# A language model tower: expert routing and scatter moved into the attention batches, expert items run in one sequence, shared runs ordered 2 and 6

## What was changed

The routing of batch b-1 is done inside batch b of `towers`: 12 small VectorE steps in unit 2, nine small matmuls and nine small VectorE steps in unit 3, and 16 scatters on GpSimd after unit 3, straight from the normalised rows in SBUF. Only the last batch is routed and scattered at the start of `experts`, from a reloaded copy. A running base carries the counts between batches, so the adds across 64 tiles and the reloads of rows go. Eight of the 32 zeroing pieces are issued in `prepare`, the others in units 0 to 7, three in each. The 40 expert items form one sequence. Two shared runs precede the experts and six follow, and the combining is spread over these six, 10 or 11 tiles in each of the first five; eight tiles are combined after the last. The ring of gathered rows has 8 places (7 before), and index and weight tiles are read in place instead of being copied.

```diff
+ZERO_PIECES, ZERO_FIRST, ZERO_UNITS = 32, 8, 8
...
+CHOOSE = [f"c{n}" for n in range(12)]
+PLACE = [f"p{n}" for n in range(9)]
+
+
+def zero_queue(sp, keep, piece):
+
+    sp.dma_start(keep["queue"].rearrange("(n p r) c -> n p r c", p=P, r=FILL // P)[piece],
+                 keep["zero"][:].unsqueeze(1).to_broadcast([P, FILL // P, C])).then_inc(keep["zeroed"].sem, 16)
+
+
+def choose(nc, keep, r, n):
+
+    tt, red = nc.vector.tensor_tensor, nc.vector.tensor_reduce
+    lg = keep["logits"][:, r * TILES * E:(r + 1) * TILES * E].rearrange("p (t e) -> p t e", e=E)
+    best = keep["best"][:, r * TILES:(r + 1) * TILES, :]
+    hot, equal, other, rank = keep["hot"], keep["equal"], keep["place"], keep["rank"]
+    wide = lambda x: x.unsqueeze(2).to_broadcast([P, TILES, E])
+    falling = keep["falling"][:].unsqueeze(1).to_broadcast([P, TILES, E])
+    k, step = divmod(n, 6)
+    if step == 0:
+        return red(best[:, :, k], (other[:] if k else lg), AX.X, ALU.max)
+    if step == 1:
+        return tt(equal[:], (other[:] if k else lg), wide(best[:, :, k]), ALU.is_equal)
+    if step == 2:
+        return tt(equal[:], equal[:], falling, ALU.mult)
+    if step == 3:
+        return red(rank[:], equal[:], AX.X, ALU.max)
+    if step == 4:
+        return tt(hot[k][:], equal[:], wide(rank[:]), ALU.is_equal)
+    if k == 0:
+        return nc.vector.scalar_tensor_tensor(out=other[:], in0=hot[0][:], scalar=MASKED, in1=lg, op0=ALU.mult, op1=ALU.add)
+    return tt(keep["sel"][:, 0:TILES * E].rearrange("p (t e) -> p t e", e=E), hot[0][:], hot[1][:], ALU.add)
+
+
+def place(nc, keep, r, n, counts):
+
+    tt = nc.vector.tensor_tensor
+    hot, equal, value = keep["hot"], keep["equal"], keep["place"]
+    slot = keep["slot"][:, r * TILES:(r + 1) * TILES, :]
+    wide = lambda x: x.unsqueeze(1).to_broadcast([P, TILES, E])
+    if n == 0:
+        return tt(value[:], counts[:, 0:TILES * E].rearrange("p (t e) -> p t e", e=E), wide(keep["base"][:]), ALU.add)
+    if n == 1:
+        return tt(keep["base"][:], counts[:, TILES * E:(TILES + 1) * E], keep["base"][:], ALU.add)
+    if n == 2:
+        return tt(equal[:], value[:], wide(keep["limit"][:]), ALU.is_ge)
+    if n == 3:
+        return nc.vector.scalar_tensor_tensor(out=value[:], in0=equal[:], scalar=float(E * CAP), in1=value[:],
+                                              op0=ALU.mult, op1=ALU.add)
+    if n in (4, 6):
+        return tt(equal[:], hot[(n - 4) // 2][:], value[:], ALU.mult)
+    if n in (5, 7):
+        return nc.vector.tensor_reduce(slot[:, :, (n - 5) // 2], equal[:], AX.X, ALU.add)
+    return nc.vector.tensor_copy(keep["scatter"][:, r * TILES:(r + 1) * TILES, :], slot)
+
+
+def count_tokens(pe, keep, out):
+
+    sel = keep["sel"]
+    pe.matmul(out, keep["before"][:], sel[:], start=True, stop=False)
+    for d in range(1, TILES + 1):
+        ins = pe.matmul(out[:, E * d:], keep["ones"][:], sel[:, 0:(TILES + 1 - d) * E], start=False, stop=d == TILES)
+    return ins
...
+            sp.wait_ge(zero_made, 1)
+            for piece in range(ZERO_FIRST):
+                zero_queue(sp, keep, piece)
...
-        y = x2
         yT = sb("yT", [P, KT, T])
+        y = yT[:].rearrange("p k t -> p (k t)").rearrange("p (t c) -> p t c", c=C)
...
-                sp.dma_start(keep["queue"].rearrange("(n p r) c -> n p r c", p=P, r=FILL // P)[u],
-                             zero[:].unsqueeze(1).to_broadcast([P, FILL // P, C])).then_inc(zeroed.sem, 16)
+                if u < ZERO_UNITS:
+                    each = (ZERO_PIECES - ZERO_FIRST) // ZERO_UNITS
+                    for piece in range(ZERO_FIRST + each * u, ZERO_FIRST + each * (u + 1)):
+                        zero_queue(sp, keep, piece)
...
-                        if s == TURN_STEP and p == 0 and left:
+                        if s == TURN_STEP and p == 0:
                             if left >= 2:
                                 pe.wait_ge(m_dve.sem, m_dve.by(f"m{TURN_AT - 3}", u + 2))
-                            max_turn(u + 1)
+                            if q == UB - 1 and not at_first(b):
+                                pe.wait_ge(route.sem, route.by(CHOOSE[-1], b - 1))
+                                count_tokens(pe, keep, counts).then_inc(counted.sem, 1)
+                            if left:
+                                max_turn(u + 1)
...
+            def back(b, more):
+                if at_first(b):
+                    return
+                if b == 1:
+                    alone(pool, zeroed.sem, zeroed.by(0), waited_pool)
+                alone(pool, b_norm.sem, b_norm.by("xn7", b - 1), waited_pool)
+                alone(pool, route.sem, route.by(PLACE[-1], b - 1), waited_pool)
+                for t in range(TILES):
+                    for n in range(TOPK):
+                        at = keep["scatter"][:, (b - 1) * TILES + t, n:n + 1]
+                        nc.gpsimd.indirect_dma_start(
+                            out=keep["queue"], out_offset=bass.IndirectOffsetOnAxis(ap=at, axis=0),
+                            in_=x2[:, t], in_offset=None, bounds_check=E * CAP - 1, oob_is_err=False,
+                        ).then_inc(scattered.sem, 16)
...
+                def choose_step(n):
+                    dve.wait_ge(*((route.sem, route.by(CHOOSE[n - 1], b - 1)) if n else (b_dve.sem, b_dve.by("gate", b - 1))))
+                    choose(nc, keep, b - 1, n).then_inc(route.sem, 1)
+
+                def place_step(n):
+                    dve.wait_ge(*((route.sem, route.by(PLACE[n - 1], b - 1)) if n else (counted.sem, counted.by("n", b - 1))))
+                    place(nc, keep, b - 1, n, counts).then_inc(route.sem, 1)
...
+                        if s == TURN_STEP and n == 1 and q == UB - 1 and not at_first(b):
+                            place_step(0)
+                            place_step(1)
...
+                    if not at_first(b):
+                        if q == UB - 2:
+                            choose_step(s)
+                        elif q == UB - 1 and s > TURN_STEP:
+                            place_step(s - TURN_STEP + 1)
...
-FIRST, SECOND = 5, 3
-RS, SRING = ALLT // (FIRST - 1), 4
-RING = 7
-RG = 2 * RING
-FULL, REST = divmod(ALLT, RG)
+FIRST, SECOND = 2, 6
+RING = 8
 AHEAD = 5
-ITEMS = 2 * QC
+ITEMS = E * QC
 MS, QT = SH // P, CH // P
+RUN = 2 * QT
 SPLIT_AT = (5, 7)
+PACE = 11
+DUE_END = [min(RUN * (FIRST + i), PACE * (i + 1) - 1) for i in range(SECOND)]
+DUE = [range(a, b) for a, b in zip([0] + DUE_END, DUE_END)]
...
+            for run in range(FIRST):
+                if run == 0:
+                    sp.wait_ge(scattered.sem, scattered.by(0))
+                    for x in range(2):
+                        load_rows(x)
...
+            pool.wait_ge(placed, 16)
+            pool.wait_ge(route.sem, route.by(PLACE[-1]))
+            for t in range(TILES):
+                for n in range(TOPK):
+                    nc.gpsimd.indirect_dma_start(
+                        out=keep["queue"],
+                        out_offset=bass.IndirectOffsetOnAxis(ap=keep["scatter"][:, late * TILES + t, n:n + 1], axis=0),
+                        in_=row[:, t], in_offset=None, bounds_check=E * CAP - 1, oob_is_err=False,
+                    ).then_inc(scattered.sem, 16)
+            for e in range(2):
+                split_weights(e)
+                split_down(e)
...
+            pool.wait_ge(weigh.sem, weigh.end())
             for x in range(2):
-                alone(pool, eo_stored[x].sem, eo_stored[x].before(E // 2), waited_pool)
-            gather(0, RG)
-            for i in range(1, FULL):
-                gather(i, RG)
-            gather(FULL, REST)
+                pool.wait_ge(eo_stored[x].sem, eo_stored[x].before(ITEMS // 2))
+            for t in range(ALLT):
+                k = t % RING
+                if t >= RING:
+                    pool.wait_ge(combined.sem, combined.by(f"{t - RING}"))
+                for n in range(TOPK):
+                    nc.gpsimd.indirect_dma_start(
+                        out=g_row[:, k, n], out_offset=None, in_=keep["expert_out"],
+                        in_offset=bass.IndirectOffsetOnAxis(ap=keep["gather"][:, t, n:n + 1], axis=0),
+                    ).then_inc(gathered[k].sem, 16)
...
+            pe.wait_ge(route.sem, route.by(CHOOSE[-1]))
+            count_tokens(pe, keep, counts).then_inc(counted, 1)
...
+            turn(0)
+            for x in range(ITEMS):
+                if x % QC == 0:
+                    pe.wait_ge(we_split.sem, we_split.by(f"low{x // QC}"))
+                pe.wait_ge(e_act.sem, e_act.by(f"t{x}_1"))
+                pe.wait_ge(e_dve.sem, e_dve.by(f"t{x}_1"))
+                gate_up(x, 0)
+                if x + 1 < ITEMS:
+                    turn(x + 1)
+                if x:
+                    down(x - 1)
+                    pe.wait_ge(e_dve.sem, e_dve.by(f"m{x - 1}_1"))
+                gate_up(x, 1)
+            down(ITEMS - 1)
+            pe.wait_ge(e_act.sem, e_act.end())
```

(214 more changed lines are left out.)

511 lines of the change are left out of this document (130 added, 381 removed).

## The computation

```python
h = embed[hashed_ids] @ proj_w.T * scale                       # 8 x 1024 x 256
h = h + attention(layernorm(h))
x = layernorm(h).reshape(8192, 256)
logits = x @ gate_w.T                                          # 8192 x 8
scores = softmax(logits)
topk_w, topk_idx = top_k(scores, 2)
topk_w = topk_w / (topk_w.sum(-1) + 1e-20)
pos = cumsum(one_hot(topk_idx.reshape(-1), 8), axis=0) - 1     # place in the expert's queue
keep = pos_of_token < 2560
comb = scatter_add(topk_w * keep)                              # 8192 x 8
y = sum_e comb[:, e] * ((silu(x @ we_gate[e].T) * (x @ we_up[e].T)) @ we_down[e].T)
sh = (silu(x @ ws_gate.T) * (x @ ws_up.T)) @ ws_down.T
out = h + y + sh
```

## Where the time went without the edit

| | |
|---|---|
| time, median of 3 runs | 2364.91 us (2361.86 to 2365.64) |
| the profiled execution | 2367.3 us, span 2365.5 us |
| TensorE matmul busy | 2067.4 us, 87% |
| VectorE / ScalarE / GpSimd busy | 1429.1 / 1059.8 / 846.3 us |
| 128 scatters on GpSimd (L1533) | 1000 ns each, 58.0 us idle before them in all |
| 128 gathers on GpSimd (L1555) | 1012 ns each, 136.5 us idle before them in all |
| VectorE `TENSOR_REDUCE` mx<-sm (L1097, attention) | 741.3 us in 1216 instructions |

### One profiled run, no edit

The page is one execution under the profiler, slowest core; times in us unless marked ns, Lnnn a source line. Parts: engine busy times, 40 slices in busy tenths (PEclk is TensorE's granted clock), DMA queues, the critical chain, the costliest instruction groups (busy, mean ns, idle before and its releaser), DMA issues. The chain is left out here.

```text
span 2365.5 us, 34764 instructions
## 1 busy us (share of the span) xinstructions
PE 2067.4 (87%) x13253; PEld 1335.5 (56%) x13253; DVE 1429.1 (60%) x2745; ACT 1059.8 (45%) x1556; POOL 846.3 (36%) x1119
## 2 busy tenths in 40 slices
PE   4689999999999999999999999569968998999890
PEld 4435454464563463464464443448757887888680
DVE  3386777677777768777767782272214454544463
ACT  1306746647647646646646656321113343433110
POOL 2404235245245235334333223236760100000777
PEclk9759999999999999999999999779988999999895
DMA  3335425525525524524534322146654333332786
GB/s 103 98 61 120 104 64 119 127 71 120 120 72 112 120 77 107 131 80 93 131 95 105 82 57 89 58 140 221 206 189 160 103 130 124 108 107 90 249 245 199
DMA packets 185378, 283.19 MB, mean 120 GB/s; under 512 B 22940, under 2 KB 152604, under 8 KB 178972
## 3 DMA queue, kind: packets, MB, share of 16 engines
q1 hardware_dynamic: 170876, 245.30, 37.5%
q0 software_dynamic: 14336, 35.67, 5.1%
HBM read 145.79 MB, written 135.00 MB: 119 GB/s over the span
## 5 line engine op out<-in xcount | busy, mean ns | idle before, releaser
L1097 DVE TENSOR_REDUCE mx<-sm 128x1 f32<-128x512 f32 (+3 forms) x1216 | 741.3, 656 | 171.0 <-PE sm L637 160.2
L884 ACT ACTIVATE prob<-st 128x1024 f32<-128x1024 f32 (+3 forms) x768 | 593.2, 810 | 315.2 <-PE st L683 308.7
L637 PE MATMUL sm<-ka,qa 96*128 96x128 bf16 (+3 forms) x2304 | 449.0, 286 | 27.5 <-DMA ka<-qk_parts 16.4
L987 POOL TENSOR_SCALAR_AFFINE_SELECT prob<-prob 128x256 f32<-128x256 f32 x512 | 207.7, 408 | 635.3 <-ACT prob L884 630.7
L683 PE MATMUL st<-qa,ka 99*128 99x512 bf16 (+3 forms) x1536 | 388.0, 336 | 35.2 <-ACT prob L884 16.8
L637 PEld LDWEIGHTS sm<-ka,qa 96*128 96x128 bf16 x2304 | 191.1, 100 | 332.2 <-DVE mx L1097 206.9
L698 PE MATMUL pv<-prob,v 128*32 128x512 f32 (+3 forms) x3072 | 330.8, 504 | 3.3 <-POOL prob L987 2.8
L683 PEld LDWEIGHTS st<-qa,ka 99*128 99x128 bf16 x1536 | 130.9, 100 | 196.7 <-ACT prob L884 66.6
L1555 POOL DMA_INDIRECT room<-expert_out,idx x128 | 129.5, 1012 | 136.5 <-DMA expert_out<-eo 98.0
L961 POOL TENSOR_TENSOR parts<-prob,parts 128x512 bf16<-128x512 f32 x64 | 73.7, 1167 | 250.2 <-ACT parts L827 246.9
L1533 POOL DMA_INDIRECT queues<-row,idx x128 | 127.9, 1000 | 58.0 <-issue 33.9
(11 more groups left out here) (214 smaller groups left out, 3671.9 us busy)
## 6 DMA issues: line engine op xcount, KB each, us to landing
qk_parts<-parts SPq DMA_DIRECT2D x64, 384.0 KB, 2.6
ka<-qk_parts SPq DMA_DIRECT2D x192, 128.0 KB, 7.9
queues<-zero SPq DMA_DIRECT2D x32, 640.0 KB, 3.4
xg<-queues SPq DMA_DIRECT2D x40, 512.0 KB, 4.3
expert_out<-eo SPq DMA_DIRECT2D x40, 512.0 KB, 2.9
qa<-qk_parts SPq DMA_DIRECT2D x32, 384.0 KB, 4.9
h_rows<-hx SPq DMA_DIRECT2D x8, 1024.0 KB, 4.4
qa<-qk_parts SPq DMA_DIRECT2D x32, 256.0 KB, 5.7
```

Source lines behind the costliest of these rows:

```text
L637: ins = pe.matmul(sm[:, max_bank(k), w * x:w * (x + 1)], qa[0:AUG, slot, hh, P * i:P * (i + 1)], ka[0:AUG, slot, hh, k0:k0 + w], start=par ...
L884: a(prob[:, n % 4, :, off:BANK], st[:, 2 * p:2 * p + 2, off:BANK], ACT.Exp).then_inc(a_exp.sem, 1)
L987: nc.gpsimd.affine_select(out=at, in_=at, compare_op=ALU.is_ge, fill=0.0, base=0, pattern=[[0, 2], [1, P]], channel_multiplier=-1).then_in ...
L1097: nc.vector.tensor_reduce(mx[:, heads[0]:heads[-1] + 1, i, part], sm[:, max_bank(k), 0:w * len(heads)].rearrange("p (h k) -> p h k", k=w), ...
```

## On the chip

Run time went down by 4.7%.

The changed kernel takes 2252.52 us (median of 4 runs, 2250.84 to 2254.4) against 2364.32 us before on the same chip: a ratio of 0.9528, 95% interval 0.9516 to 0.954, so 112 us less. The forecast was 2285 us, 2260 to 2315: the direction is right, the gain is larger than the range allowed.

A forecast was written before the change was run, and what follows sets the result against it. After attention, a chain of routing on VectorE, then TensorE, then GpSimd's indirect DMAs was taken as the bound. Terms -40 - 18.8 - 10 - 12 - 5 + 12 = -74 gave 2291; 6 for the clock gave 2285 us, range 2260 to 2315.

The forecast's parts named there:

- both chains: Ahead of and behind TensorE's work: routing on VectorE and GpSimd's indirect DMAs were limits that move beside TensorE's work.
- 40 us off the tail: After the last shared run: 56.5 us of gathers and combining become a store, reload, eight combines and store, 16 us.
- 16 scatters would just fit: GpSimd between attention batches: 16 scatters at 0.95 + 0.30 us take 20.0 us in a gap of 22.2 us.
- the price of the scatters: Ahead of the experts: TensorE's 18.8 us wait for first rows goes, with 16 scatters instead of 128 before it.
- Expert ends: Expert stage: four ends of runs cost up to 4.1 us each; three vanish, 12 us less.
- a warmer clock at the experts' start: Start of the experts' stage: may give 6 us more, moving the forecast from 2291 to 2285 us.
- 12 us for routing, scatters and zeroing: Seven attention batches: 10 us in all for small steps and lateness, plus 2 for zeroing ahead of the first loads.
- an earlier start of the routing: Start of routing: it began 5.57 us late, behind the constants; 5 us less.
- 1.5 us per batch: Each of seven attention batches: added for small routing steps and some lateness, 10 us in all.
- The first shared run: First shared run: 51.3 us against 36.7 for the next; still starts cold, so 10 of the 14.6 go.

## Afterwards

### Why the gain was larger than forecast

**The main cause of the 112 us, and what was right.** Two chains of indirect DMAs on GpSimd stood in line with TensorE, 128 scatters ahead of the experts and 128 gathers behind them, about 1.3 us each, and the change laid both beside TensorE's work. With all scatters put back ahead of the experts, and everything else as changed, the kernel took 2358.95 us: TensorE waited 109.5 us for the experts' first rows, and all but 3 us of the gain was gone. With the order of five and three shared runs put back alone it took 2299.92 us, 47 us of the gain lost, with a tail of 52.7 us after TensorE's last matmul. The two do not add up, since the order of two and six is worth something only with the scatters elsewhere: two shared runs of 37 us can't hide 128 scatters. By stretches of the two traces, 42.7 us of the gain come from the tail behind the last shared run and 29.3 from ahead of the experts' first rows; 20.8 come from the expert items in one sequence, 14.3 from the first shared run without the routing between its steps, and 9.2 from the other shared runs.

The forecast named both chains. It took 40 us off the tail by replacing 56.5 us with a store, a reload and eight combines; 57.4 us became 14.7. It also said that 16 scatters would just fit the 22.2 us that GpSimd has between two batches; at the pair of batches looked at they took 20.4 us, and GpSimd's next step then still waited 0.54 us for ScalarE.

**The step that failed most: the price of the scatters was read from one wait.** The forecast took 18.8 us, TensorE's wait for the experts' first rows. But the shared run ahead of that wait was itself held up by the same scatters: it took 47.1 us where 36.6 is undisturbed. Both together, 65.9 us, became 36.6, which is 29.3 us. The trace of before shows how the run was held. In it SyncE's DMAs go out in the order of its program, and in that stretch it stood in waits for scatters ahead of reusing their row tiles. The waits of SyncE's queue from 1700 to 1770 us (total, times, longest), then the timeline:

```profile
SPq L1398 <- DMA queues<-row,idx: 53.3, 22, 4.0
```

```profile
1740.45 1.23 SPq L1367 DMA_DIRECT2D xs<-x_cols  x2
...
1747.60 1.06 ACT L1707 ACTIVATE xs_h<-xs 128x1024 fp32r<-128x1024 f32 x1 [15.20 <-DMA xs<-x_cols]
...
1748.68 1.22 DVE L1772 TENSOR_TENSOR xs_l<-xs,xs_h 128x1024 fp32r<-128x1024 f32 x1 [15.57 <-ACT xs_h L1707]
...
1752.89 9.38 PE L1623 MATMUL dn<-wsd,inner 128*128 128x256 f32 x32 [8.79 <-DVE out_s L1790]
```

The load of the next run's columns came out at 1740.45. ScalarE and VectorE stood at the split of those columns for 15 us, with the current run's products behind it in their programs, and TensorE waited 8.79 us. In the changed kernel with five runs ahead of the experts again, but only the last batch's scatters in that stage, the fifth run took 36.6 us with no wait behind it. The Trainium skill, in "DMA: Bandwidth & Descriptors", section "Anatomy of one DMA — SWDGE (gpsimd) path", says that DMA engines do not wait on semaphores: a wait happens on the issuing sequencer before dispatch. The trace agrees: the 53.3 us of waits stand in SyncE's own queue.

**Runs behind the experts left out of the sum.** The forecast had no term for the shared runs other than the first. Six runs took 234.3 us before and 225.1 us after. Most of it is the pace of the combines, which stand in VectorE's order between the shared products and wait for gathers: with 14 tiles beside each, three runs took 122.4 us before, and with 14 or 15 they took 124.4 us when five runs ahead and three behind were put back in the changed kernel; with 10 or 11 tiles the first three took 115.4 us. VectorE's waits for gathered rows in these stretches were 14.7, 27.5 and 5.8 us, and TensorE's waits for VectorE 8.8, 13.0 and 5.2.

**Expert ends under-sized.** Three inner ends of runs at 4.1 us each were to give 12 us, from the wait that the trace named; a warmer clock at the experts' start was guessed, from no row, to give 6 more. The stage became 20.8 us shorter. With four runs of ten items put back, the stage took 15.7 us more, 5.2 us an end: 10.6 us of waits in all, since shorter waits stay in the single sequence, and 5.0 us more of busy time, with the matmuls at a granted clock of 0.50 behind the three waits of 4.13 us. At the first end in the kernel before, the clock stayed at 0.50 for longer after the same wait:

```profile
1881.00:1886.30 5.30, 5.25 (x24) 5.26 (x25) 0.00 (x0) 0.60 (x1) 0.00 (x0) 0.50 0.01 3
```

These 24 down products take 2.9 us at full clock (1871.05 to 1874.0 in the same trace), and 5.3 here. No run isolated the other 5.1 of the 20.8 us, but the two traces account for them: the kernel before had two waits for rows inside the stage, 3.4 us, that the changed kernel has not, and its matmuls were busy 1.5 us longer than with the runs of ten put back. The guessed 6 us did not come: the third item's transposes started 14.6 us into the stage before and 14.0 after, so the start gave 0.6.

**Costs over-sized.** The forecast charged 12 us for routing, scatters and zeroing, and took back 5 for an earlier start of the routing: 7 us more. It was 0.9. VectorE's first step behind the last attention batch came at 1495.05 instead of 1493.05, so seven batches' routing and all the zeroing cost 2.0 us together (1.1 and 3.2 in two other traces with the same attention part), against 1.5 us per batch in the forecast. The last batch's normalisation then lost 3 us more, behind the scatters of the batch ahead of it: TensorE's wait for it is 17.9 us, and 14.8 with the scatters beside the attention left out. Routing one batch instead of eight, without the late start, gave 4.3 back: from the copy of the last logits to the first shared matmul, 14.8 us instead of 19.1. What TensorE waits for there is no longer the routing but, for 10.7 us, the load of the shared weights, which SyncE issued at 1542.41:

```profile
PE gu L1342 <- DMA wsd<-in_ws_down: 10.7, 1, 10.7
```

**The first shared run.** It was to lose 10 of its 51.3 us and keep a cold start. It lost 14.3, from 52.4 to 38.1. Before, TensorE waited 10.4 us of it for products that VectorE made between routing steps, and the clock was 0.82 in its first 24 us; after, there are no such waits, and the clock is 0.89 for 13 us and then 1.0. That is read from the two traces; no run isolated it.

Summed up, the forecast's terms came to -80 us and the stretches to -115.4. The missing 35.6 us are 10.5 at the scatters, 9.2 at the other shared runs, 6.1 at the costs, 4.3 at the first shared run, 2.8 at the expert items and 2.7 at the tail. All of these have one sign, and the range had too little room for that on the faster side. Only the first and in part the expert items share a cause: a stall was priced by the wait that the trace names for it, without the stall upstream that had the same cause, and without the clock behind it.

### What to carry to other kernels

When a chain on another engine is moved off TensorE's path, price it by the whole stretch against an undisturbed copy of the same work (here 65.9 against 36.6 us), not by the last wait that names it: SyncE's queue here handed the delay on to a load that had nothing to do with the scatters. Count the slow matmuls behind a removed wait as well as the wait. And test the parts of a change together: the order of two and six was worth 47 us with the scatters elsewhere, but with the scatters all ahead of the experts the kernel was back within 3 us of its old time.

### What the runs showed of the hardware

An indirect DMA of 128 rows of 1 KB held GpSimd for about the same time wherever it stood: 991 ns on average for the scatters beside the attention, with VectorE busy in most of that time, 1000 ns for the scatters of before and 974 ns for the gathers of the changed kernel, with 0.30 us of issue ahead of one where nothing else held it.

A wait of 4.13 us was enough for the granted clock to stand at 0.50 (1.2 GHz) behind it, at all three inner ends of the kernel before and at all three with runs of ten put back. How long it stayed there differed: about 3 us at five of these ends and 6 us at the first of the kernel before. The Trainium skill, in "TensorE: Matmul & The Clock Gate", Part 1, has 1.2 GHz as the clock of an idle engine; the rows agree, with 0.50 behind the wait. Behind the wait of 2.8 us at the end of the last item, the granted clock of the next 3 us was 1.00 in the kernel before, 0.59 in the changed kernel and 0.50 with runs of ten.
